# A decoder block on one core: four phases as one program, the context's first steps under the attention's last batch

### What is the reference?

```python
x = x + attn(layernorm(x))            # 16 query heads, 4 key heads of 16, low-rank q and kv, rope, causal softmax, @ Wout + bout
x = x + xattn(layernorm(x), ctx, ctx) # see below
x = x + ffn(layernorm(x))             # gelu(x @ ternary(W1).T + b1) @ ternary(W2).T + b2

def xattn(Q, K, V):                   # 16 heads of 64, no softmax
    q = heads(ln1(Q) @ wq); k = heads(ln1(K) @ wk); v = heads(ln1(V) @ wv)
    out = (l2norm(q) @ l2norm(k).T) @ v
    x = Q + out @ wo + bo
    return x + gelu(ln2(x) @ w1 + b1) @ w2 + b2

def ternary(w):
    scale = max(mean(abs(w)), 1e-8)
    return clip(round(w / scale), -1, 1)
```

### What does the change do?

One block instead of two, without the barrier. Each phase takes the one before it as a function and hands it what it may call in between. To make room, buffers of the phases get their own places at the right or left end of SBUF, and prepare and mix take over the semaphores of the first two phases. The core of the diff, in the order of the phases:

```diff
 # project, sync: after the last stores are issued, before their landing is waited for
             for k in range(2):
                 stores(B - 2 + k, k)
+            behind["maxima"]()
             for k in range(2):
                 sp.wait_ge(v_out[k], 16)
 # attend
-        EARLY = 2
-        SPLIT_BATCHES = -(-(len(splits) - 2 * EARLY) // (KVH * TT // 2))
+        SPLIT_BATCHES = -(-len(splits) // (KVH * TT // 2))
 # attend, gpsimd
             split(0)
+            split(1)
             pool.wait_ge(released, 1)
             pool.sem_inc(released, -1)
-            weights(EARLY)
-            split(1)
-            weights(EARLY)
             for b in range(SPLIT_BATCHES):
                 batch(True, 1)
...
-            batch(False, 0)
+            batch(False, 0, behind)
 # attend, sync
-            front({"constants": constants, "first batch": first_batch})
-            maxima(0, 0)
+            front({"constants": constants, "first batch": first_batch, "maxima": lambda: maxima(0, 0)})
...
-            batch(B - 1, 1, False, False, False)
+            batch(B - 1, 1, False, False, False, behind)
 # attend, scalar
             batch(False, False)
+            behind()
             out(KVH - 1)
 # attend, tensor
             front({"rows": first_rows})
+            for unit in range(AB):
+                score_rows(0, 1, unit)
             maxima(psS[0], 0)
             pe.wait_ge(exp_done, 1)
             pe.sem_inc(exp_done, -1)
-            for unit in range(len(AUNITS)):
+            for unit in range(AB, len(AUNITS)):
                 score_rows(0, 1, unit)
...
             left = batch(1, False, False)
+            pe.wait_ge(A_free, 4)
+            pe.sem_inc(A_free, -4)
+            behind()
             pe.wait_ge(exp_done, left)
             pe.sem_inc(exp_done, -left)
             for j in range(TT):
                 values(1, KVH - 1, j)
-            pe.wait_ge(A_free, 4)
-            pe.sem_inc(A_free, -4)
 # prepare
-        units = [(C_, c) for c in range(C)] + [(S_, 0)]
-        units += [(K_, 0, 0), (K_, 0, 1), (V_, 0, 0), (V_, 0, 1)] + [(T_, 0, q) for q in range(4)]
+        ahead = [(C_, c) for c in range(C)]
+        units = ahead + [(K_, 0, 0), (K_, 0, 1), (S_, 0), (V_, 0, 0), (V_, 0, 1)] + [(T_, 0, q) for q in range(4)]
 # prepare, sync: context() goes to the last batch's group 0, the ternary weights to its group 3
+            def context():
+                sp.dma_start(cx[:, :, :], a["ctx_1024"].rearrange("(t b) s f -> (b s) t f", b=BT)).then_inc(cx_in, 16)
+                sp.dma_start(ident[:, :], a["ident"]).then_inc(const_in, 16)
+                for name, at, n in w["vectors"]:
+                    sp.dma_start(vecs[at:at + n, :], a[name].rearrange("(c p) -> c p", p=P)).then_inc(small_in, 16)
+                sp.dma_start(wo[:, :, :], a["L0_xattn_wo"].rearrange("(c p) n -> p c n", p=P)).then_inc(wo_in, 16)
+            front({0: context, KVH - 1: ternary_weights})
+            sp.sem_inc(o_stored, 1)
 # prepare, gpsimd: var and rstd of the context, behind the mask of group 2, tile 0 of the last batch
+            front({(2, 0): context})
 # prepare, scalar: columns, cnh and cnT of both C units (context), ahead of the last out(3)
+            front(context)
+            absolute(0)
+            for u in units[len(ahead):]:
 # prepare, vector: the memsets of bdh and bdl, until now ahead of the C units
                     ternary(tile, u[1], *terns[u[1]][1:])
                     if u[1] == 0:
+                        dve.wait_ge(o_stored, 1)
+                        dve.sem_inc(o_stored, -1)
+                        nc.vector.memset(bdh[:, :, :].bitcast(F32), 0.0)
+                        nc.vector.memset(bdl[:, :, :].bitcast(F32), 0.0).then_inc(zeroed, 1)
                         key_norms(0)
 # prepare, tensor: the transposes of the columns and of the context (context), ahead of the last values
+            front(context)
+            for u in units[len(ahead):]:
```

More of the change, by code:

```diff
@@ L120, in sem @@
         def sem(name):
-            return sems.enter_context(nc.semaphore("p1_" + name))
+            return sems.new("p1_" + name)
         UNITS = 3
@@ L553, in attend_programs @@
         starts = [G * sum(widths[:j]) for j in range(TT)]
-        probs = sb("probs", [P, 2, G * sum(widths)], F32)
-        o = sb("o", [P, 2, S], F32)
+        stage = [sb(f"stage{i}", [P, SPLIT], F32, "right") for i in range(2)]
+        qs_0 = sb("qs0", [P, H, S], BF16, "right")
+        ks_0 = sb("ks0", [P, KVH, S], BF16, "right")
+        v_0 = sb("v0", [P, KVH, TT, 2 * D], F32, "right")
+        probs_0 = sb("probs0", [P, G * sum(widths)], F32)
+        qs = [qs_0, sb("qs1", [P, H, S], BF16)]
+        ks = [ks_0, sb("ks1", [P, KVH, S], BF16)]
+        v = [v_0, sb("v1", [P, KVH, TT, 2 * D], F32)]
         ident = sb("ident", [P, P], F32)
@@ L569, in attend_programs @@
         mrows = sb("mrows", [MROWS * NG, KVH, P], BF16)
-        stage = [sb(f"stage{i}", [P, SPLIT], F32) for i in range(2)]
+        probs = [probs_0, sb("probs1", [P, G * sum(widths)], F32)]
+        o = sb("o", [P, 2, S], F32)
         psA = [ps(f"psA{i}", [P, S]) for i in range(4)]
@@ L628, in load_values, with sync @@
             two = slice(z * KVH // 2, (z + 1) * KVH // 2)
-            queue.dma_start(v[:, k, two].rearrange("p g t n -> p (g t n)"),
+            queue.dma_start(v[k][:, two].rearrange("p g t n -> p (g t n)"),
                             scr["v"][b].rearrange("p (z n) -> p z n", z=2)[:, z]).then_inc(kv_in[k][z], 16)
-        def sync(sp, front):
+        def sync(sp, behind, front):
             def constants():
@@ L665, in turn_over, with batch @@
                     load_values(sp, b, k, g // 2)
-            def batch(b, k, first, more, has_next):
+            def batch(b, k, first, more, has_next, behind={}):
                 for g in range(KVH):
@@ L678, in batch @@
                         load_queries(1, 1, g + 1)
+                    if g in behind:
+                        behind[g]()
             def first_batch(n):
@@ L700, in sync, with vector @@
                 sp.sem_inc(o_out[i], -16)
-        def vector(dve, front):
+        def vector(dve, behind, front):
             def constants():
                 nc.vector.memset(mask[:, 0:S - P], 0.0)
-                nc.vector.memset(ks[SROWS:P, :, :, :], -1.0).then_inc(minus_set, 1)
+                for k in range(2):
+                    last = nc.vector.memset(ks[k][SROWS:P, :, :], -1.0)
+                last.then_inc(minus_set, 1)
             def masks():
@@ L730, in vector, with gpsimd @@
                     nc.vector.engine_nop().then_inc(maxima_done, 1)
-        def gpsimd(pool, front):
+        def gpsimd(pool, behind, front):
             def causal(g, j):
-                square = probs[:, g % 2, starts[j]:starts[j] + G * widths[j]].rearrange("p (r q) -> p r q", r=G)[:, :, 0:P]
+                square = probs[g % 2][:, starts[j]:starts[j] + G * widths[j]].rearrange("p (r q) -> p r q", r=G)[:, :, 0:P]
                 pool.wait_ge(tile_done, 1)
@@ L765, in weights, with batch @@
                         done[0] += 1
-            def batch(has_next, some):
+            def batch(has_next, some, behind={}):
                 for g in range(KVH):
@@ L785, in gpsimd, with scalar @@
                 batch(True, 0)
-            batch(False, 0)
-        def scalar(act, front):
+            batch(False, 0, behind)
+        def scalar(act, behind, front):
             front({})
@@ L833, in scalar, with tensor @@
             batch(False, False)
+            behind()
             out(KVH - 1)
-        def tensor(pe, front):
+        def tensor(pe, behind, front):
             def score_rows(k, g, unit):
@@ L850, in score_rows @@
                 for z in range(n):
-                    last = nc.tensor.matmul(bank[:, z * w:(z + 1) * w], qs[0:SROWS, k, g * G + r0 + z, i * P:(i + 1) * P],
-                                            ks[0:SROWS, k, g, 0:w], start=True, stop=(n == 1))
+                    last = nc.tensor.matmul(bank[:, z * w:(z + 1) * w], qs[k][0:SROWS, g * G + r0 + z, i * P:(i + 1) * P],
+                                            ks[k][0:SROWS, g, 0:w], start=True, stop=(n == 1))
                     if n > 1:
@@ L866, in score_cols @@
                 w = widths[j]
-                key = ks[0:SROWS + MROWS, k, g, j * P:(j + 1) * P]
+                key = ks[k][0:SROWS + MROWS, g, j * P:(j + 1) * P]
                 for z in range(n):
                     h = g * G + r0 + z
-                    last = nc.tensor.matmul(bank[:, z * w:(z + 1) * w], key, qs[0:SROWS + MROWS, k, h, j * P:S],
+                    last = nc.tensor.matmul(bank[:, z * w:(z + 1) * w], key, qs[k][0:SROWS + MROWS, h, j * P:S],
                                             start=True, stop=True)
@@ L880, in values @@
                     at = starts[j] + r * w
-                    last = nc.tensor.matmul(psO[32 * r:32 * r + 32, j * P:S], v[:, k, g, j, :],
```

(100 more changed lines are left out.)

165 lines of the change are left out of this document (74 added, 91 removed).

### What does the profiler show before the change?

One profiled execution on the slowest core, in us unless ns is written; L12 is line 12 of the kernel. 1 busy time (PEld: TensorE's weight loads), 2 busy tenths in 40 slices (PEclk: granted clock), 3 DMA queues, 4 the chain that ended last, 5 costly groups with the idle time before them and its releaser, 6 DMA issues. The chain is left out here.

```text
span 1198.2 us, 23498 instructions
## 1 busy us (share of the span) xinstructions
PE 1024.0 (85%) x7133; PEld 762.4 (64%) x7133; DVE 797.4 (67%) x1737; ACT 651.3 (54%) x1155; POOL 368.8 (31%) x516
## 2 busy tenths in 40 slices
PE   3677578999999974896688999999999999998997
PEld 1444334444444423775577878788787887877986
DVE  5888867778787814865575656577566675658454
ACT  1333236777777764453346474654746547455554
POOL 0333358875333331011312221321213212221120
PEclk9777769999999996897789999999999999999999
DMA  3233545543333103367421012120121101010001
GB/s 100 89 117 97 168 120 155 150 132 106 96 111 90 38 33 138 132 263 252 160 89 54 28 44 71 70 66 9 65 71 70 58 12 70 18 71 1 19 1 36
DMA packets 56597, 103.93 MB, mean 87 GB/s; under 512 B 10257, under 2 KB 36369, under 8 KB 52433
## 3 DMA queue, kind: packets, MB, share of 16 engines
q1 hardware_dynamic: 53728, 96.29, 24.2%
q0 software_dynamic: 1920, 6.03, 1.7%
q10 hardware_dynamic: 880, 0.74, 0.2%
HBM read 63.05 MB, written 39.58 MB: 86 GB/s over the span
## 5 line engine op out<-in xcount | busy, mean ns | idle before, releaser
L820 ACT ACTIVATE p_probs<-p_psS 128x512 f32<-128x512 f32 (+1 forms) x352 | 179.6, 557 | 71.3 <-ACTq L819 70.5
L719 DVE CUSTOM_DVE_ANT_0 p_psA<-p_psA,p_mask 128x512 f32<-128x512 f32 (+1 forms) x256 | 155.2, 648 | 61.2 <-DVEq L717 59.6
L1906 DVE TENSOR_TENSOR p_hl<-p_h,p_hh 128x512 fp32r<-128x512 f32 x128 | 100.8, 789 | 120.8 <-DVEq L1905 120.1
L1723 ACT ACTIVATE p_h<-p_psG,w_columns 128x512 f32<-128x512 f32 x128 | 88.2, 689 | 128.6 <-ACTq L1722 127.9
L851 PE MATMUL p_psA<-p_ks,p_qs 96*128 96x512 bf16 (+3 forms) x512 | 141.6, 312 | 13.8 <-PEq L849 12.5
L870 PE MATMUL p_psS<-p_qs,p_ks 99*128 99x256 bf16 (+3 forms) x512 | 129.0, 304 | 18.4 <-PEq L895 13.4
L2188 PE MATMUL p_psY<-p_n,p_hh 128*128 128x256 f32 x512 | 105.0, 288 | 8.2 <-PEq L2179 4.7
L738 POOL TENSOR_SCALAR_AFFINE_SELECT p_probs<-p_probs 128x512 f32<-128x512 f32 x128 | 80.4, 634 | 95.7 <-POOLq L737 94.9
L2188 PEld LDWEIGHTS p_psY<-p_n,p_hh 128*128 128x128 f32 x512 | 84.5, 192 | 16.5 <-issue 15.3
L870 PEld LDWEIGHTS p_psS<-p_qs,p_ks 99*128 99x128 bf16 x512 | 44.2, 98 | 74.4 <-issue 55.5
L1629 POOL TENSOR_TENSOR p_var<-p_mv,p_eps 128x4 f32<-128x4 f32 x24 | 7.1, 297 | 262.3 <-POOLq L1635 193.6
(11 more groups left out here) (260 smaller groups left out, 2753.3 us busy)
## 6 DMA issues: line engine op xcount, KB each, us to landing
p_n<-n_parts SPq DMA_DIRECT2D x16, 1024.0 KB, 5.9
p_qs<-q_parts SPq DMA_DIRECT2D x192, 64.0 KB, 2.2
o_sums<-p_o SPq DMA_DIRECT2D x32, 256.0 KB, 2.1
n_parts<-p_nh SPq DMA_DIRECT2D x8, 1024.0 KB, 3.9
n_parts<-p_nl SPq DMA_DIRECT2D x8, 1024.0 KB, 6.8
q_parts<-p_part SPq DMA_DIRECT2D x48, 128.0 KB
p_x<-in_x_dram SPq DMA_DIRECT2D x8, 512.0 KB, 4.3
p_o<-o_sums SPq DMA_DIRECT2D x16, 256.0 KB
```

The costliest lines, as they stand in the source:

```text
L719: nc.vector.tensor_tensor_reduce(out=bank[:, 0:w], in0=bank[:, 0:w], in1=mask[:, S - w:S], scale=1.0, scalar=MASKED, op0=ALU.add, op1=ALU.max,
L820: nc.scalar.activation(probs[:, g % 2, at:at + n * w], psS[place(s, turn) % SB][:, 0:n * w], ACT.Exp, scale=SCALE).then_inc(exp_done, 1)
L1723: nc.scalar.activation(h[:, s, :], psG[s][:, :], ACT.Gelu, bias=bias[:, m:m + 1])
L1906: nc.vector.tensor_tensor(hl[:, s, :], h[:, s, :], hh[:, s, :].bitcast(F32), ALU.subtract).then_inc(h_parts, 1)
```

### How fast was the old version?

| | before |
|---|---|
| median of 3 runs | 1203.91 us (1198.09 to 1205.66) |
| the profiled execution, time | 1200.01 us |
| its span | 1198.2 us |
| mean granted TensorE clock | 0.936 |

### Faster or slower?

Change in run time: -1.5%.

| | before | after |
|---|---|---|
| median | 1203.51 us (1198.09 to 1205.66, 4 runs) | 1184.88 us (1182.25 to 1187.37, 4 runs) |
| ratio to before | | 0.985, 95% interval 0.9822 to 0.9877 |
| span of the profiled execution | 1198.2 us | 1180.5 us |
| mean granted TensorE clock | 0.936 | 0.941 |

A forecast was written before the change was run, and what follows sets the result against it. The prediction took the kernel to be bound by chains across engines at two seams, with TensorE mostly idle there. Gains of 5 + 12 = 17 us off 1203.9 gave 1187 us, range 1175 to 1197.

The forecast's parts named there:

- 5 us from the attention's start: Start of the attention: first exponential about 3 us sooner, first group 3.8 us shorter, 1.5 us given back; net 5 us.
- 12 us from the seam between attention and preparation: Attention to preparation: key matmuls 17 us sooner, part given back, first product near 466.3 instead of 478.3; 12 us.
- The key matmuls start 0.9 us behind the last copy: Attention to preparation: context work goes under the last batch, so key matmuls start near 448.3 instead of 465.2, 17 us sooner.
- Key matmul to first product grows from 13.1 to 18 us: Preparation: absolute sum after the last copy, threshold after both key tiles, memsets before key norms; 18 us instead of 13.1.
- What follows shifts as a whole.: Behind the first product of keys and values: a chain of the same work, shifting whole by the 12 us.
- First exponential near 159.5: Attention's start: maxima transfer issued about 152.8, queued behind stores; first exponential near 159.5 instead of 162.4, about 3 us.
- The first group then lasts about 9.5 us.: Attention's first group: no weight splits in front, second group's maxima unbroken; 13.3 us falls to about 9.5, giving 3.8.
- The fourth batch of weight pieces gives back 1.5 us.: Attention's fourth batch: two more groups carry weight pieces, at some 0.7 us each, giving back 1.5 us.
- The strongest way to the other side: GpSimd's pieces delay fourth-batch causal masks, and lost clock makes context transposes hold back the last store: 1206 us.

### Why was the prediction right in its sum, and where it missed?

The forecast was 1187 us, in a range of 1175 to 1197; measured were 1184.9 us, 18.6 us below the 1203.5 before. The forecast's sum had 5 us from the attention's start and 12 us from the seam between attention and preparation. In the two profiled executions the span fell by 17.7 us: 2.9 of it up to the attention's last copy, 14.8 behind it. The sum held because one term was too large by 2 and the other too small by 3 (2 up to the first product of keys and values, 0.8 behind it). That the two misses cancel is luck. The split is also less certain than the sum: four kernels with the same program up to the attention's last batch had its last copy at 442.4 to 447.6 us in their profiled executions.

The main cause is the overlap at the seam. With all of the context's steps put behind the attention again, in one program all the same, the kernel took 1201.3 us, 16.4 more than the kernel after and a ratio of 0.9998 to before (0.9975 to 1.0022). That it falls back to the time before although it keeps the new start (last copy 5.0 us sooner) is because it also keeps the new order of preparation, which costs 4.2 us from the last copy to the end. The steps are the context's load, its statistics on VectorE and GpSimd, its transposes on TensorE and its split on ScalarE and VectorE. They stood in a row behind the attention's last copy, 17.8 us up to the first key matmul, and little of that was work; now that distance is 0.7 us. About 12.6 of the 17 us are loads and statistics: with only the transposes and copies behind the attention the distance was 5.0 us. The barrier between the two blocks was not it: one program without the overlap still took 17.6 us over that distance.

Point by point:

- *The key matmuls start 0.9 us behind the last copy, 17 us sooner at the seam.* Right: 0.7 behind it, 17.1 sooner.
- *Key matmul to first product grows from 13.1 to 18 us, since the threshold now waits for the keys and the memsets stand ahead of the norms.* Right in kind, too dear by 1.8: it took 16.2. With the context's steps, or only its transposes and copies, put behind the attention it took 17.7. The difference is TensorE's clock: granted 1.00 from 445 to 450 us after the change, where before it was 0.50 at the key matmuls (465 to 470 us), behind a stretch in which TensorE worked 0.4 of 10 us. The second and later key matmuls took 0.39 to 0.40 us each instead of 0.63, and from the first of them to the threshold, which now comes behind them, it took 3.3 us, and 4.9 with the context's steps behind the attention. The forecast's term for this stretch has nothing for the clock. The Trainium skill (TensorE: Matmul & The Clock Gate, section "Wait — 56ns, not 53.3ns?") has matmuls of 512 columns start 426.7 ns apart at the low level and 215.7 at the high one; the traces agree at the low level, with 0.43 us before the change (465.77 to 466.20), and stand a little above the high level's figure after it, at 0.24 (445.49 to 445.73).
- *What follows shifts as a whole.* Right: the product came 16.9 us sooner, the end 17.7. With the key norms moved ahead of the ternary threshold the product came another 2.0 us nearer to the key matmuls and the end 2.4 nearer to the last copy.
- *First exponential near 159.5, as the maxima's transfer goes at 152.8 and queues behind the stores.* The time was right (159.8), the reason was not. The transfer went at 155.0, because ScalarE was issuing the next batch's 14 key and value loads from 143.1 to 154.3 and copied the maxima only then; and TensorE, whose remaining row scores wait for that copy, reached the first column scores at 159.1, straight behind them. Nor did the transfer queue to any effect: from its issue to the first exponential it took 4.8 us, and 4.9 before, where the forecast has 6.7. A transfer 2.2 us later than forecast and a way 1.9 us shorter gave the right time by luck. ScalarE's issuing held the copy by about 1.6 us in this execution (the transposes that it reads ran at 152.6) and by 0 to 0.7 in three others with the same start. With seven of those loads issued by SyncE it no longer held it; the copy came at 153.35, which is within the 153.0 to 153.7 of those three, and the span was 3.0 us shorter (one run), 1.9 of them in a first group at a higher clock. The Trainium skill (DMA: Bandwidth & Descriptors, section "Issuing engines are not separate DMA queues") says that several issuing engines save only the sequencer's time to initiate a transfer, "usually small relative to the DMA itself"; in this trace it was some 0.8 us for each transfer, against a median of 3.4 from issue to landing of the key loads, so the trace agrees for one; the 14 together took ScalarE 11.2 us.
- *The first group then lasts about 9.5 us.* This is the term that failed: 11.3 us (159.84 to 171.14). The 3.8 us that it was to bring were 2.0. The forecast took the length of a later group; in the first one TensorE ran at a granted clock of 0.50 up to 165 us. In the kernel with seven loads on SyncE that clock was 0.94 from 160 to 165 us and the group took 9.4 us. The split between the two parts of the start was wrong as well: with the four weight pieces back ahead of the first batch and all else kept, the first exponential came at 158.4, but the second group at 176.0, no sooner than the 175.8 before the change (one run). Without pieces in front the early maxima count; with them they brought the second group nothing.
- *The fourth batch of weight pieces gives back 1.5 us.* It gives back about 0.5: the four groups of that batch took 34.9 us, and 34.3 before. The forecast had compared early groups, which are slow for other reasons, with late ones.
- *Not in the forecast:* 1.2 us in the last batch, where GpSimd computes the context's deviation (0.20 and 1.04 us) between two masks (with the context's steps behind the attention they are gone); and some 2 us in the fifth group, where ScalarE stood idle for 1.56 and 3.08 us instead of 1.16 and 1.53. The copies of output around that group stand 11.7 to 14.0 us apart in every kernel made of one program, also with the start as before, and 10.5 before the change; no run shows why. With the attention's start written as before the change the kernel took 7.2 us more than the kernel after, not the 2.9 us that the attention shows against before: of the difference some 3 us lie in a later, slower start of that kernel than before the change (its first maxima were copied at 155.8 us, against 152.4), for which these runs have no reason. That stays open.

The strongest way to the other side, that GpSimd's pieces and a late last store eat the gain, did not come. ScalarE's context copies do hold back the last copy, by about 1 us (the values' last matmuls end at 443.2, the copy starts at 444.5; before the change it started 0.2 behind them), but the first key matmul does not wait for it.

### What carries over to other kernels?

At a seam between two phases, look at the distance from the last work of one to the first real work of the next, and count how many engines hand on to each other in it: 17.8 us here held a load, a few small operations and 9 transposes, and putting them under the last batch won most of the 18.6 us, while taking the barrier away won 0.2 us. Price a start-up group by itself and not by a steady one: clock, queues and in-order neighbours are different there. And whatever a busy queue of issues or background work stands in front of waits for it: here weight pieces on GpSimd held back the first mask by 7.5 us and the second group by 5, and load issues on ScalarE held back a copy of 0.27 us by up to 1.6 us.

### What did the runs show of the hardware?

- Issuing is work on the issuing engine: 14 transfers took ScalarE 11.2 us (143.12 to 154.34), some 0.8 us each, while the same engine's copy of 0.27 us stood behind them. The same 14 took 9.5 to 11.1 us in the other kernels that issue them there.
- With nine small transposes ahead of the last values TensorE had a granted clock of 1.00 for them: 2.36 us for 32 matmuls instead of 3.6 to 3.9 without the transposes. That holds for three of five profiled executions with the transposes ahead; in the other two the values took 4.0 us all the same, at a granted clock of 0.66 and 0.69.
- The clock at the first group moved more than the work did: granted 0.50 in 160 to 165 us in one kernel and 0.94 in another that differed in where seven loads were issued, and the group took 11.3 and 9.4 us. Three more kernels with the loads where the first has them had 0.50 as well, and 11.6 to 11.9 us.
